# Base rows moved from VectorE to ScalarE and GpSimd, with more warming products on TensorE, in a vision-transformer tower

## The edit

Each base row becomes two steps: ScalarE multiplies the normalised row by its flag into one of five buffers (`base_part`), GpSimd adds that to `h` (`base_row`). Tiles 0 to 5 are done in the last turns of the sweep, tiles 6 to 10 behind it, on GpSimd behind its first power of -1/2 in the tail. The flags of the last group, which VectorE made late in the tail, are made within the sweep. In the first attention TensorE runs three warming products before the transposes of tiles 0, 1, 2, 9 and 10, ahead of its wait for the probabilities; and ahead of the third group's gathers ten warming products stand where four stood.

```diff
--- before.py
+++ after.py
@@ -262,7 +262,7 @@
             T5 xhi xlo w1a w1b ra rb hi half w2 h5
             T6 xT6 qkv rope rope_sum v6 tq qz
             qm7 kb vm7 S7 smx7 ex7 sum7 pn7 pt7 PT7 pv7 oT7 op7 h7
-            rw tw G9 rank9 acc flag base aug t_row t_base t_scat
+            rw tw G9 rank9 acc flag part base aug t_row t_base t_scat
             tv sc t_ang t_sin t_hn t_T t_hnT t_next t_qkv t_v t_rot t_sub
             t_exp t_o t_pj t_g t_y""".split()
         s = {n: sem(n) for n in names}
@@ -361,6 +361,7 @@
         own9, rank9_, ge9 = (cut(arena_a, at, [R, n9]) for _ in range(3))
         flag9 = cut(arena_a, at, [R, T])
         oh9 = cut(arena_a, at, [R, T, W3])
+        part9 = cut(arena_a, at, [R, 5, D])
         at = [0]
         t_p = cut(arena_b, at, [W3, NSEL, D])
         t_pv = cut(arena_b, at, [W3, NSEL, D])
@@ -591,13 +592,18 @@
                 p3 = pr7[:, t % 3, :].rearrange("p (n k) -> p n k", k=S)
                 g.tensor_tensor(p3, p3, spread(sm7[:, t % 2, 2, :], 2, [R, H, S]), ALU.mult).then_inc(s["pn7"], 1)
 
+            def base_row(t):
+
+                pool.wait_ge(s["part"], t + 1)
+                g.tensor_tensor(h[:, t, :], h[:, t, :], part9[:, t % 5, :], ALU.add).then_inc(s["base"], 1)
+
             sweep((pn7, AT_ATT1 + 3), (rope_sum, AT_QKV + 3), (lambda t: add_row(t, B2, "xn1", "hb1"), AT_FFN + 4),
                   (lambda t: rsqrt(t, "st1", N_ST1, "rs1", N_RS1), 0), (constants, 0, 1), (h0, 3),
                   (lambda t: rsqrt(t, "z", N_Z, "rs2", N_RS2), 2), (ln_scale(0), AT_CHOICE), (bf16_parts, 13, 1),
                   (pn0, AT_ATT0 + 4), (low_, 14, 8), (ln_scale(1), AT_FFN - 1),
                   (lambda t: add_row(t, BO, "xn0", "hb0"), AT_ATT0 + 3), (clear, AT_QKV, 1),
                   (augment, AT_FFN + 1, 2), (vm7_, AT_ATT1 + 3), (ln_scale(3), AT_ROUTE), (ln_scale(2), AT_QKV - 1),
-                  (lambda t: add_row(t, BP, "xn2", "hb2"), AT_QKV + 3))
+                  (lambda t: add_row(t, BP, "xn2", "hb2"), AT_QKV + 3), (base_row, AT_ROUTE + 7, 6))
 
 
             for i in range(2):
@@ -607,6 +613,9 @@
                 pool.wait_ge(s["sc"], 2 + 3 * i)
                 g.tensor_tensor(t_sc[:, 3 + 4 * i:4 + 4 * i], t_sc[:, 2 + 4 * i:3 + 4 * i], mhalf[0:W3, :],
                                 ALU.pow).then_inc(s["sc"], 1)
+                if i == 0:
+                    for t in range(6, T):
+                        base_row(t)
             pool.wait_ge(s["t_row"], 2)
             pool.wait_ge(s["stored"], 2 * 16 * T)
             g.indirect_dma_start(t_b, None, out, bass.IndirectOffsetOnAxis(t_idx[:, 0:1], 0)).then_inc(s["t_base"], 16)
@@ -860,13 +869,6 @@
                 l(v.tensor_reduce(ge9[:, 0:n], eq, AX.X, ALU.add))
                 l(v.tensor_scalar(flag9[:, a:b], ge9[:, 0:n], KSEL - 0.5, None, ALU.is_gt), False)
 
-            def base_row(t):
-
-                k = next(k for k, (a, b) in enumerate(ROUTED) if a <= t < b)
-                dve.wait_ge(s["flag"], 3 * (k + 1))
-                v.scalar_tensor_tensor(h[:, t, :], xa[:, t, 0:D], flag9[:, t:t + 1], h[:, t, :], ALU.mult,
-                                       ALU.add).then_inc(s["base"], 1)
-
             h5 = lambda t: residual(t, 1, ps[0:R, w2_bank(t), 0:D], "w2", "h5")
             sweep((rope, AT_QKV + 3), (gw_v, 0, 1),
                   (lambda t: residual(t, 0, ps[0:R, 7, 0:D], "op0", "h4"), AT_ATT0 + 7), (kb0, AT_ATT0 + 1), (vm0_, AT_ATT0 + 1),
@@ -877,7 +879,7 @@
                   (lambda t: softmax_top(t, S7_ps, sm7, pr7, "S7", "pt7", "smx7", S), AT_ATT1 + 1),
                   (lambda t: residual(t, 2, op7_ps, "op7", "h7"), AT_ATT1 + 5),
                   (lambda t: norm_stats(t, 3, "h7", 1), AT_ROUTE), (rw, AT_ROUTE + 1),
-                  (whole(token_weights), AT_ROUTE + 1), (whole(rank9), AT_ROUTE + 2), (whole(flags), AT_ROUTE + 4, ROUTED[-1][0]), (base_row, AT_ROUTE + 7, ROUTED[2][0]),
+                  (whole(token_weights), AT_ROUTE + 1), (whole(rank9), AT_ROUTE + 2), (whole(flags), AT_ROUTE + 4),
                   (lambda t: norm_stats(t, 2, "h5", 1), AT_QKV - 1), (lambda t: norm(t, 2), AT_QKV),
                   (lambda t: softmax_sum(t, sm0, pr0, "ex0", "pn0", "sum0", KK), AT_ATT0 + 3),
                   (lambda t: norm(t, 1), AT_FFN), (lambda t: norm_stats(t, 1, "h4", 1), AT_FFN - 1), (xlo_, AT_FFN + 1),
@@ -912,8 +914,6 @@
             for j in range(1, NSEL):
                 l(v.tensor_tensor_reduce(t_s3, ps[0:W3, 5, (j - 1) * S:j * S], t_x[:, MASK_AT:TOKEN_AT], 1.0 / SCALE, 0.0,
                                          ALU.mult, ALU.add, t_mm[:, j:j + 1]))
-            for t in range(ROUTED[2][0], T - 3):
-                base_row(t)
             dve.wait_ge(s["t_sin"], 2)
             l(v.tensor_tensor(f[3], f[3], C("sign", W3), ALU.mult))
 
@@ -961,9 +961,6 @@
                                    t_sc[:, 9:10]).then_inc(s["t_row"], 1)
             dve.wait_ge(s["t_row"], 1)
             v.tensor_tensor(t_idx[:], t_sc[:, 9:10], C("imrow", W3), ALU.add).then_inc(s["t_row"], 1)
-            flags(len(ROUTED) - 1)
-            for t in range(T - 3, T):
-                base_row(t)
             dve.wait_ge(s["t_v"], 2)
             dve.wait_ge(s["sc"], 6)
             v.scalar_tensor_tensor(t_hn, t_x1, t_sc[:, 7:8], B("ln2", W3), ALU.mult, ALU.mult).then_inc(s["t_hn"], 1)
@@ -1129,6 +1126,14 @@
                         last = a.activation(kbd7[:, t % 2, m, g, :], view[:, DC + m, :], ACT.Copy, scale=C("head")[:, g:g + 1])
                 last.then_inc(s["kb"], 1)
 
+            def base_part(t):
+
+                k = next(k for k, (a, b) in enumerate(ROUTED) if a <= t < b)
+                act.wait_ge(s["flag"], 3 * (k + 1))
+                if t >= 5:
+                    act.wait_ge(s["base"], t - 4)
+                a.activation(part9[:, t % 5, :], xa[:, t, 0:D], ACT.Copy, scale=flag9[:, t:t + 1]).then_inc(s["part"], 1)
+
             sweep((gw_, 0, 1), (lambda t: exps(t, pr7, "smx7", "ex7"), AT_ATT1 + 2), (v6_, AT_QKV + 3), (xT1_, 0), (zn_, 3), (absum, 8, 4), (xT6_, AT_QKV + 1),
                   (lambda t: norm(t, 0), AT_CHOICE + 1), (q0, AT_ATT0 + 1),
                   (xs_, AT_CHOICE + 6), (lambda t: probsT(t, PT0, 2 * KK, 4, "pt0", "pv0", "PT0"), AT_ATT0 + 5),
@@ -1138,8 +1143,11 @@
                   (lambda t: relu_(t, 1, "w1b", "rb"), AT_FFN + 3, T + 1),
                   (lambda t: probsT(t, PT7, 2 * S, 2, "pt7", "pv7", "PT7"), AT_ATT1 + 4),
                   (lambda t: norm(t, 3), AT_ROUTE + 1),
-                  (lambda t: outT(t, oT7, 1, 7, 2 * RP, "pv7", "op7", "oT7"), AT_ATT1 + 4), (qk7, AT_QKV + 3))
+                  (lambda t: outT(t, oT7, 1, 7, 2 * RP, "pv7", "op7", "oT7"), AT_ATT1 + 4), (qk7, AT_QKV + 3),
+                  (base_part, AT_ROUTE + 7, 6))
             a.activation(gam[:, 0:1], mhalf[:], ACT.Sin)
+            for t in range(6, T):
+                base_part(t)
             act.wait_ge(s["t_T"], 1)
             a.copy(t_hnT, ps[:, 4, 0:DC * W3].rearrange("p (c r) -> p c r", c=DC)).then_inc(s["t_hnT"], 1)
             act.wait_ge(s["t_ang"], 1)
@@ -1337,14 +1345,16 @@
                                      other_b[:].unsqueeze(1).broadcast_to([R, HC, KK]), start=False, stop=True)
                 last.then_inc(s["S0"], 1)
 
-            def pT_(t, pr, w, bank, on, free, name, before):
-
-                pe.wait_ge(s[on], t + 1)
+            def pT_(t, pr, w, bank, on, free, name, before, warm=()):
+
                 if t == 0:
                     for done, n in before:
                         pe.wait_ge(s[done], n)
                 if t >= 1:
                     pe.wait_ge(s[free], t)
+                if t in warm:
+                    keep_warm(3, bank)
+                pe.wait_ge(s[on], t + 1)
                 for p in range(PAIRS):
                     o = (p % 4) * RP
                     last = m_.transpose(ps[0:w, bank + p // 4, o:o + R], pr[:, t % 3, p * w:(p + 1) * w], ident[0:R, 0:R])
@@ -1527,12 +1537,12 @@
                   (lambda t: w1(t, 1, "rb", "w1b"), AT_FFN + 3, T + 1),
                   (only(w2, 0), AT_FFN + 5), (only(w2, 1), AT_FFN + 4), (pj, 1), (gamps, 13, 1), (between, 12, 3), (G, AT_CHOICE + 4),
                   (imp, AT_CHOICE + 3), (gx, AT_CHOICE + 5), (T2, AT_CHOICE + 1),
-                  (lambda t: pT_(t, pr0, 2 * KK, 4, "pn0", "PT0", "pt0", (("xT2", T), ("hid", T))), AT_ATT0 + 4),
+                  (lambda t: pT_(t, pr0, 2 * KK, 4, "pn0", "PT0", "pt0", (("xT2", T), ("hid", T)), (0, 1, 2, 9, 10)), AT_ATT0 + 4),
                   (pv0, AT_ATT0 + 5), (S0, AT_ATT0 + 2), (hidp, AT_CHOICE + 2), (q_, AT_ATT0), (kv_, AT_ATT0),
                   (lambda t: project(t, oT0, wo0, ps[0:R, 7, 0:D], "oT0", "h4", "op0", "xs", T), AT_ATT0 + 6),
                   (drain, AT_ATT1 + T + 1, 2),
                   (lambda t: pT_(t, pr7, 2 * S, 2, "pn7", "PT7", "pt7", (("rb", T + 1), ("h5", T))), AT_ATT1 + 3),
```

(2 more changed lines are left out.)

## What the kernel has to compute

```python
# layer 1, attention over the k most important tokens of each image
scores = jnp.where(sparse_mask[:, None, None, :] == 0, -jnp.inf, scores)
attn = jax.nn.softmax(scores, axis=-1)
out = jnp.einsum('bhqk,bhkd->bhqd', attn, V)
...
# layer 4, x is the normalised h
weights = (x @ router_w)[..., 0] + router_b[0]
topv, topi = jax.lax.top_k(weights, k)                 # k = 4
sel_mask = (weights > topv[:, -1][:, None]).astype(x.dtype)
sel_idx = jnp.sort(topi[:, :k - 1], axis=1)
x_sel = x[bidx, sel_idx]                               # three tokens of each image
... # one attention and one feed-forward layer on x_sel give x2
out = jnp.zeros_like(x).at[bidx, sel_idx].set(x2 * w_sel[..., None])
return out + x * (1.0 - sel_mask)[..., None]           # added to h by the caller
```

## Where the time went without the edit

| | |
|---|---|
| median of 3 runs | 335.93 us (334.13 to 338.31) |
| the profiled execution | 334.63 us, span 332.7 us |
| busy, share of the span | PE 91%, VectorE (DVE) 71%, GpSimd (POOL) 53%, ScalarE (ACT) 47% |
| chain that ended last | PE 53%, DVE 21%, POOL 12%, issue 6%, ACT 4%, DMA 3% |
| mean granted TensorE clock | 0.99 |

### Profiler output for the unedited kernel

How to read it: one execution, slowest core, us unless ns; L and a number is a source line. 1 busy time by engine, 2 the same in 40 slices (tenths; PEclk the granted TensorE clock), 3 DMA queues, 4 the chain that set the end, 5 groups by cost and what they waited for, 6 DMA issues and landing times.

```text
span 332.7 us, 7475 instructions
## 1 busy us (share of the span) xinstructions
PE 303.4 (91%) x2685; PEld 246.0 (74%) x2685; DVE 235.0 (71%) x640; ACT 156.4 (47%) x421; POOL 176.4 (53%) x285
## 2 busy tenths in 40 slices
PE   8998999999798979989999998999999979967985
PEld 8786888977586758879997665677777857746863
DVE  2999699588956877747775547656666797977930
ACT  3235776332443256835553545665666653430230
POOL 0498867473835366614452443886766658510021
PEclk9999999999999997999999999999999999979999
DMA  7999600100000300000000022011111110180010
GB/s 222 263 325 273 169 4 2 44 0 2 2 0 2 127 2 3 0 2 1 3 0 2 15 57 69 16 41 43 40 46 31 43 42 29 24 299 16 27 38 24
DMA packets 16985, 19.53 MB, mean 59 GB/s; under 512 B 4457, under 2 KB 14151, under 8 KB 16950
## 3 DMA queue, kind: packets, MB, share of 16 engines
q1 hardware_dynamic: 16854, 18.87, 19.9%
q0 software_dynamic: 96, 0.20, 0.2%
HBM read 16.48 MB, written 2.56 MB: 57 GB/s over the span
## 4 chain that ended last, share of the span: by engine, by line
PE 53%; DVE 21%; POOL 12%; issue 6%; ACT 4%; DMA 3%; SPq 1%; DVEq 0%; ACTq 0%; POOLq 0%
PE ps L1450 6%; PE ps L1421 5%; PE ps L1378 4%; PE ps L1478 4%; PE ps L1407 3%; POOL rs L489 3%; PE ps L1350 3%; PE ps L1496 3%; PE ps L1453 3%; PE ps L1173 3%; PE ps L1519 3%; DMA cst<-in_consts 3%; PE ps L1302 2%; PE ps L1231 2%; POOL arena_a L581 2%
## 5 line engine op out<-in xcount | busy, mean ns | idle before, releaser
L488 POOL TENSOR_SCALAR rs<-mv 111x1 f32<-111x1 f32 x66 | 17.7, 268 | 75.0 <-DVE mv L627 61.3
L489 POOL TENSOR_TENSOR rs<-rs,mhalf 111x1 f32<-111x1 f32 x66 | 40.0, 606 | 5.5
L1231 PE MATMUL ps<-folded,arena_a 128*111 128x256 f32 x132 | 30.3, 379 | 0.0
L803 DVE TENSOR_TENSOR arena_a<-ps,cst 111x512 f32<-111x512 f32 x11 | 7.6, 692 | 28.5 <-PE ps L1453 28.5
L558 POOL TENSOR_TENSOR h<-h,row 111x256 f32<-111x256 f32 x33 | 26.6, 807 | 0.0
L581 POOL TENSOR_TENSOR arena_a<-arena_a 111x512 f32<-111x512 f32 x11 | 14.0, 1269 | 23.5 <-DVE arena_a L806 23.5
L1231 PEld LDWEIGHTS ps<-folded,arena_a 128*111 128x111 f32 x132 | 22.3, 176 | 4.4
L774 DVE TENSOR_TENSOR h<-ps,h 111x256 f32<-111x256 f32 x33 | 13.8, 418 | 16.2 <-PE ps L1378 8.5
L1407 PE MATMUL ps<-xhi,w1q 128*128 128x224 f32 (+1 forms) x96 | 22.8, 283 | 1.7 <-ACT hhi L1096 1.7
L1129 ACT ACTIVATE early<-ps,cst 128x111 f32<-128x111 f32 x88 | 22.9, 389 | 0.0
L1179 PE MATMUL ps<-ones 128*128 128x128 f32 x156 | 21.8, 298 | 1.0 <-POOL ones L506 1.0
(11 more groups left out here) (239 smaller groups left out, 828.5 us busy)
## 6 DMA issues: line engine op xcount, KB each, us to landing
arena_a<-in_patches SPq DMA_DIRECT2D x10, 336.0 KB, 9.1
wide<-v_hbm SPq DMA_DIRECT2D x22, 96.0 KB
v_hbm<-v SPq DMA_DIRECT2D x11, 96.0 KB, 1.7
wide<-in_W1T SPq DMA_DIRECT2D x1, 1024.0 KB, 11.2
wide<-in_W2T SPq DMA_DIRECT2D x1, 1024.0 KB, 16.7
wide<-in_w1f SPq DMA_DIRECT2D x1, 1024.0 KB, 5.9
wide<-in_w2f SPq DMA_DIRECT2D x1, 1024.0 KB, 8.3
out<-h SPq DMA_DIRECT2D x10, 96.0 KB
```

Of the source, the lines that this page charges most:

```text
L488: l(g.tensor_scalar(rs[:, t, 0:1], mv[:, t, 1:2], LN_EPS, None, ALU.add))
L489: l(g.tensor_tensor(rs[:, t, 1:2], rs[:, t, 0:1], mhalf[0:R, :], ALU.pow), shift)
L1231: last = m_.matmul(ps[0:R, 2 + t % 2, 0:D], pT[:, t % 2, c, 0:R], gW[:, c, :], start=(c == 0), stop=(c == PC - 1))
```

## Measured

The changed kernel took 345.38 us (median of 10 runs, 340.83 to 346.12) against 335.85 us for the kernel before (10 runs, 333.71 to 339.74). The kernel became slower, clear of the noise, by some two to three per cent. The profiled executions, 334.63 us before and 341.07 us after, are both among the quicker ones of their kernel, so the two traces account for 6.5 us of span (332.7 to 339.2), and not for all of the 9.5 us between the medians.

A forecast was written before the change was run, and what follows sets the result against it. TensorE was taken to bound most of the span, with a chain of short steps between engines setting the end; 335.93 - 1.65 (gathers) - 0.85 (tail) + 0.6 (routing) + 0.7 (warming products) = 334.7 us, range 332.3 to 337.4.

The forecast's parts named there:

- slowest forecast case: Whole kernel: idle still lowers the clock, added products cost 2.4 us, routing 0.6 and copies 0.8 us, giving 338.9 us.
- the saving of 0.85 us: Tail: VectorE's two base rows, 0.88 us while the sines already wait, leave the path, saving about 0.85 us.
- The routing: Last probabilities' scaling starts about 2 us later behind GpSimd's first base row; about 0.6 us reaches the path.
- The gathers: Third gathers: ten warming products instead of four leave 1.6 us idle and keep the clock up, saving 1.65 us.
- The warming products in the first attention: Before the transposes of five tiles: three products take about 0.7 us and nearly fit idle time; 0.7 us net charged.

## Review

### Why the prediction was wrong

The prediction was 334.7 us (332.3 to 337.4), with 0.92 on a time within 2%; the kernel took 345.38 us against 335.85 us, and its slowest forecast case, 338.9 us, was passed as well.

**The main cause.** GpSimd's adds of the five last base rows (flag times normalised row, added to `h`) start 0.14 us ahead of the VectorE multiplication that scales the gathered rows and that the whole tail waits for. While GpSimd adds, the multiplication doesn't end: it takes 3.15 us in place of 0.48 us. That is 2.67 us by which TensorE's twelve passes that project the scaled rows start late. TensorE idles 3.44 us ahead of them in place of 0.76, its granted clock falls to a mean of 0.62, and the passes take 4.52 us in place of 2.83 us, 1.69 us more. The two base rows that VectorE did beside them before, 0.88 us, are gone, and so from the start of the passes to the reduction of the scores (L942) it is only 0.85 us more (6.14 us in place of 5.29). From there on the two tails take the same time. So 2.67 + 0.85 = 3.5 us of the 3.6 us by which the tail is longer (32.8 against 29.2) are accounted for, and the tail is the largest part of the 6.5 us between the two traces.

With these five rows back on VectorE and all else of the change in place the multiplication took 0.48 us, the projections 2.83 us and the tail 29.4 us. The median fell to 338.36 us, by more than the tail's 3.4 us; in that trace the third gathers had the full clock as well. With the five adds merely held back until the multiplication was done, the multiplication and the projections had the same short times, the tail took 30.5 us and the kernel 341.31 us.

The Trainium skill, page "SBUF — State Buffer", section "Who interferes with whom", says that a VectorE instruction with two inputs in SBUF contends with a GpSimd instruction that reads SBUF, that the first to issue takes the port pair for its whole instruction and that the other "fully blocks". This case agrees as to who waits: the multiplication reads two SBUF operands and issued second. The measured wait is longer than one instruction, though: it outlasted all five adds.

**The step that failed.** The prediction took the later base rows to fall into idle time of ScalarE and GpSimd, charged them nothing and booked 0.85 us as saved. An engine's idle time was read as free, without asking what its work does to the engine beside it. In program order the adds stand right behind the power of -1/2 that the multiplication waits for too, so the two start together. That a GpSimd instruction can hold VectorE the trace of the kernel before had shown. Two instances of one VectorE operation on three numbers of each row, and the GpSimd instruction beside the first (timeline, 276 to 293 us):

```profile
277.66 1.18 POOL L592 TENSOR_TENSOR arena_b<-arena_b 111x592 f32<-111x592 f32 x1
277.70 1.16 DVE L861 TENSOR_SCALAR arena_a<-arena_a 111x3 f32<-111x3 f32 x1
...
291.33 0.17 DVE L861 TENSOR_SCALAR arena_a<-arena_a 111x3 f32<-111x3 f32 x1
```

With GpSimd at work beside it the operation takes 1.16 us and ends with it; alone it takes 0.17 us. GpSimd's other adds of 111x256 took 0.73 us in the kernel before (median of 33). So a wait of one add at least could have been charged, and up to 3.6 us feared for five in a row; these rows don't show whether VectorE is let in between them. The wait measured 2.67 us. No run shows the saving of 0.85 us by itself: in the kernel after, the slower passes cover it.

**The routing, foreseen in part.** The routing is where VectorE ranks the groups of tiles and TensorE gathers their chosen rows. The prediction said that GpSimd's first base row, placed ahead of the last probabilities' scaling, would put 0.6 us on the path. From the first to the second gathers the kernel took 13.39 us in place of 12.73, and with the rows of tiles 0 to 5 two turns later 12.72: 0.67 us. What the prediction left out is the same hold once more: from the second to the third gathers 7.51 us in place of 6.74, since two of the ranking's operations took 0.59 and 0.91 us beside GpSimd's adds. With the rows of tiles 0 to 5 back on VectorE that stretch is 6.74 us again.

**The gathers, wrong.** The prediction booked 1.65 us for the third group's gathers at full clock, by ten warming products ahead of them in place of four (the two rows it read, 3.50 and 1.92 us, differ by 1.58). In the kernel after they took 3.57 us, at the lower clock as before (3.50), behind 2.29 us of idle time in place of the 1.6 us forecast; the longer ranking made it so. With the warming products alone the idle time was 1.52 us and the gathers took 1.92 us, as foreseen; but in that trace the scores of the last tile ran at the lower clock, 3.31 us in place of 1.79, and both profiled executions took 334.63 us. The longer idle time isn't the whole cause: with the last five rows on VectorE, and with the rows of tiles 0 to 5 two turns later, 2.28 us of it was followed by gathers of 1.92 us. So what put the gathers of the kernel after at the lower clock stays open.

**The warming products in the first attention** were charged 0.7 us. With all the warming products and no other part of the change the scores of the second attention began at 198.4 us in place of 197.6, 0.8 us later. With the base rows alone, without these products, they began at 198.0 us, so a single trace can't tell the charge closely.

**What adds up, and what stays open.** 1.4 us ahead of the first gathers, 1.5 us between them and the tail, and 3.6 us in the tail make up the 6.5 us between the traces. Of the 1.4 us, 0.45 us was there when the scores of the last tile began; these then ran at the lower clock (3.28 us in place of 1.79), and why is not shown: with the base rows alone they took 2.72 us, and with the warming products and either the rows of tiles 0 to 5 or those of tiles 6 to 10 back on VectorE 1.79 us.

The medians lie 9.5 us apart, and the 3 us beyond the traces stay open. Three variants of the changed kernel (tiles 0 to 5 back on VectorE, their rows two turns later, the last five adds held back) show another stretch at the lower clock, between 55 and 70 us, which the traces of before and after lack: in them the last hidden products for the choice of the tokens, in the same order, began at 77.9, 79.6 and 80.4 us, in place of 75.8 before and 75.2 after the change. The mean granted clock of most executions of the kernel after, 0.965 to 0.97 against 0.98 in the profiled one, fits such a loss of some 4 us. No trace was taken of one of those executions. The kernel before had executions of such a clock too (339.77 us at 0.965, 338.52 us at 0.97), and whether and why the changed kernels meet it more often was not settled.

### What to carry to other kernels

Before work moves to an idle GpSimd, look in the trace for the VectorE operations that will run at the same time and that the end waits for: the same operation with and without a GpSimd neighbour gives the price of one GpSimd instruction (here 1.16 against 0.17 us), and a series of adds can cost all of them (3.15 against 0.48 us for five). Work that nobody waits for is placed behind the operation that all wait for, by a wait if need be: one line took the tail from 32.8 to 30.5 us. A stall ahead of TensorE can be charged twice, once as idle time and once as slower passes behind it: here 2.67 us and 1.69 us, of which 0.85 us was left on the path.

### What the runs showed of the hardware

VectorE's 0.48 us multiplication was held over five GpSimd adds in a row (3.0 us together) and ended 0.27 to 0.28 us after the last, in each of the four kernels that had this overlap (3.15 us each time). Operations of 16 columns, beside the same five adds once these were held back behind the multiplication, took 0.56 us in place of 0.17, about one add each. A ranking operation of 288 columns took 0.91 us in place of 0.46 beside two adds that together took 1.45 us, so that there VectorE was let in between. What decides between these was not tried.

In the tail the clock went with the overlap: in the four kernels that had it TensorE idled 3.43 to 3.57 us, and the twelve projection passes behind took 4.52 to 5.31 us; in the four without it 0.75 to 0.76 us, and 2.83 us each time.

The granted clock of TensorE has two levels here, and elsewhere the stretches at the lower one (1.2 GHz) move: the third gathers took 3.50 us in the kernel before and 1.92 us with more warming products, and the scores at 272 us took 1.79 and 3.31 us. The same 2.28 us of idle time ahead of the third gathers was followed by 1.92 us with the last rows on VectorE and by 3.48 us with the last adds held back. So the idle time right ahead of a stretch doesn't alone decide its clock. The Trainium skill, page "TensorE: Matmul & The Clock Gate", section "What's actually happening", says that the default state is the throttled one and that activity releases it; the 3.44 us of idle time in the tail followed by slow projections agrees.
